# Attention stage: another order of matmuls and ScalarE copies, and edge blocks masked by a bias

## What was changed

Three things change in `attend`. GpSimd no longer masks edge blocks: ScalarE takes the exponentials of a slot in two pieces where a slot has both an inner part and an edge, and the edge piece has a bias per partition of -1e30 for the first 64 keys and 0 for the others. ScalarE's copies at a phase's start move behind its first exponentials: the row behind the first one, the output and the sums behind the second. And TensorE issues a maxima chunk before each head's scores instead of behind it.

```diff
     def is_fixed(w, piece):
         key, start, mid, end = piece
-        return key >= (w % UPB) * TPG or end > mid
+        return key >= (w % UPB) * TPG
...
+        edge_bias = sb("edge_bias", [P, 1])
...
-            pool.wait_ge(ones_set, 3)
+            for half, value in ((slice(0, BLOCK), NEG), (slice(BLOCK, P), 0.0)):
+                pool.wait_ge(ones_set, 3 + (value == 0.0))
+                pool.memset(edge_bias[half], value).then_inc(ones_set, 1)
+            pool.wait_ge(ones_set, 5)
...
-                    if key >= (w % UPB) * TPG:
-                        p = probs[gs % 4][:, :, start:start + P]
-                        pool.affine_select(out=p, in_=p, compare_op=ALU.is_ge, fill=0.0, base=0,
-                                           pattern=[[0, QPG], [1, P]], channel_multiplier=-1
-                                           ).then_inc(fix_done, 1)
-                    else:
-                        p = probs[gs % 4][:, :, mid:end]
-                        pool.affine_select(out=p, in_=p, compare_op=ALU.is_ge, fill=0.0, base=-BLOCK,
-                                           pattern=[[0, QPG], [0, end - mid]], channel_multiplier=1
-                                           ).then_inc(fix_done, 1)
+                    p = probs[gs % 4][:, :, start:start + P]
+                    pool.affine_select(out=p, in_=p, compare_op=ALU.is_ge, fill=0.0, base=0,
+                                       pattern=[[0, QPG], [1, P]], channel_multiplier=-1
+                                       ).then_inc(fix_done, 1)
...
                 for key, start, mid, end in pieces:
-                    last = act.activation(probs[gs % 4][:, h, start:end], ps_s[tile % 3][:, start:end], ACT.Exp)
+                    if mid > start:
+                        last = act.activation(probs[gs % 4][:, h, start:mid], ps_s[tile % 3][:, start:mid], ACT.Exp)
+                    if end > mid:
+                        last = act.activation(probs[gs % 4][:, h, mid:end], ps_s[tile % 3][:, mid:end], ACT.Exp,
+                                              bias=edge_bias[:])
                 last.then_inc(exp_done, 1)
 
+            act.wait_ge(ones_set, 5)
...
             for k, w in enumerate(unit_of):
-                if w > 0 and k == phase0[w]:
-                    out_o(w - 1)
-                if w > 0 and k == phase0[w] + 2:
-                    out_sum(w - 1)
-                for what, unit, _ in items_in[k]:
-                    if what == "row":
-                        row(unit)
                 for gs in slots_in[k + 1] if k + 1 < NPH else ():
                     for h in range(QPG):
                         exponents(gs, h)
+                        if h == 0:
+                            for what, unit, _ in items_in[k]:
+                                if what == "row":
+                                    row(unit)
+                        if h == 1 and w > 0 and k == phase0[w]:
+                            out_o(w - 1)
+                        if h == 1 and w > 0 and k == phase0[w] + 2:
+                            out_sum(w - 1)
...
                 for n, (gs, h) in enumerate(tiles):
-                    scores(gs, h)
-                    upto = (n + 1) * len(some) // len(tiles)
+                    upto = n * len(some) // len(tiles) + 1
                     maxima(some[done:upto])
                     done = upto
+                    scores(gs, h)
                 maxima(some[done:])
```

## The computation

```python
x = x + layernorm(attention(layernorm(x)))   # x: 2 x 2048 x 1024, float32
x = x + layernorm(ffn_with_top2_lora(layernorm(x)))

# attention: 32 heads of 32, 8 key/value heads (4 heads share one), rope, then
nb = seq_len // 64                             # blocks of 64
bmask = (kb <= qb) & ((qb - kb < 16) | ((kb + 1) % 8 == 0))
emask = np.kron(bmask, np.ones((64, 64), dtype=bool)) & (i[:, None] >= i[None, :])
scores = jnp.where(emask, jnp.einsum('bqhd,bkhd->bhqk', q, k) / 32, finfo.min)
ctx = jnp.einsum('bhqk,bkhd->bqhd', softmax(scores), v)
out = ctx @ w_dense.T + b_dense
```

## Where the time went without the edit

| | |
|---|---|
| Median of 3 runs | 3269.59 us (3269.51 to 3269.66) |
| The profiled execution | 3268.0 us, span 3266.3 us |
| TensorE busy in the span | 3136.1 us (96%) |
| VectorE, ScalarE, GpSimd busy in the span | 2073.7, 1352.6, 1735.2 us |
| 1300 to 1700 us (in the attention stage): TensorE, VectorE, ScalarE, GpSimd busy | 391.61, 270.27, 244.77, 319.23 of 400 us |
| TensorE's granted clock, 1300 to 1700 us | 1.00 |

### Its profile

How to read it: one execution, slowest core, us unless ns; L and a number is a source line. 1 busy time by engine, 2 the same in 40 slices (tenths; PEclk the granted TensorE clock), 3 DMA queues, 4 the chain that set the end, 5 groups by cost and what they waited for, 6 DMA issues and landing times. The chain is left out here.

```text
span 3266.3 us, 52620 instructions
## 1 busy us (share of the span) xinstructions
PE 3136.1 (96%) x18656; PEld 2174.2 (67%) x18656; DVE 2073.7 (63%) x5630; ACT 1352.6 (41%) x3047; POOL 1735.2 (53%) x1059
## 2 busy tenths in 40 slices
PE   7999999799999999999999999999879999999997
PEld 5888888555555555555555555555469999988886
DVE  7677765566666666666666666666435555555554
ACT  3222222156666566656666666666611111111121
POOL 2222222258887787878787878788812222222221
PEclk9999999799999999999999999999989999999998
DMA  5333332413212222222122221231152332222221
GB/s 177 117 125 126 117 110 84 124 30 81 64 34 71 73 57 59 60 68 67 51 57 67 74 64 37 68 80 38 55 186 85 88 84 78 78 78 78 78 78 39
DMA packets 214054, 260.03 MB, mean 80 GB/s; under 512 B 48160, under 2 KB 131616, under 8 KB 213792
## 3 DMA queue, kind: packets, MB, share of 16 engines
q1 hardware_dynamic: 213792, 256.68, 27.2%
HBM read 165.85 MB, written 90.24 MB: 78 GB/s over the span
## 5 line engine op out<-in xcount | busy, mean ns | idle before, releaser
L1019 ACT ACTIVATE probs<-ps_s 128x512 f32<-128x512 f32 (+3 forms) x2368 | 954.9, 500 | 472.3 <-PE ps_s L1131 466.1
L959 POOL TENSOR_TENSOR total<-total,probs 128x2048 f32<-128x2048 f32 (+6 forms) x288 | 809.4, 2811 | 33.1 <-POOL total L959 2.7
L1131 PE MATMUL ps_s<-qp,kp 97*128 97x512 f32 (+3 forms) x2368 | 778.6, 378 | 7.9 <-ACT probs L1019 3.9
L1131 PEld LDWEIGHTS ps_s<-qp,kp 97*128 97x128 f32 x2368 | 423.8, 191 | 383.9 <-ACT probs L1019 176.0
L1065 DVE CUSTOM_DVE_ANT_0 masked<-ps_d,mask_diag 128x512 bf16<-128x512 f32 (+2 forms) x678 | 427.3, 635 | 207.8 <-PE ps_d L1110 203.7
L1110 PE MATMUL ps_d<-kp,qp 96*128 96x512 f32 (+3 forms) x1360 | 514.9, 386 | 29.7 <-DMA ident_sb<-ident_dram 16.6
L1149 PE MATMUL ps_o<-probs,v_a 128*32 128x512 f32 (+6 forms) x4736 | 481.5, 494 | 21.8 <-POOL probs L935 13.1
L1068 DVE TENSOR_REDUCE part_max<-ps_d 128x1 f32<-128x512 f32 (+4 forms) x606 | 344.4, 572 | 112.2 <-PE ps_d L1110 103.5
L1345 POOL TENSOR_TENSOR rstd<-var_eps,minus_half_f 128x1 f32<-128x1 f32 x96 | 52.9, 551 | 549.9 <-DVE var_eps L1417 549.9
L1110 PEld LDWEIGHTS ps_d<-kp,qp 96*128 96x128 f32 x1360 | 260.9, 193 | 110.7 <-DVE part_max L1065 41.7
L329 POOL TENSOR_TENSOR swapped<-swapped,cos_sin 128x512 f32<-128x512 f32 x80 | 128.9, 1611 | 351.4 <-DVE swapped L418 351.4
(11 more groups left out here) (131 smaller groups left out, 5172.5 us busy)
## 6 DMA issues: line engine op xcount, KB each, us to landing
qp<-q_hi SPq DMA_DIRECT2D x128, 256.0 KB, 3.8
xin<-x_dram SPq DMA_DIRECT2D x32, 512.0 KB, 4.0
q_hi<-hi SPq DMA_DIRECT2D x64, 256.0 KB, 2.0
q_lo<-lo SPq DMA_DIRECT2D x64, 256.0 KB, 2.4
qp<-q_lo SPq DMA_DIRECT2D x64, 256.0 KB, 4.5
o_all<-o_sb SPq DMA_DIRECT2D x64, 256.0 KB, 2.2
ctx_t<-o_all SPq DMA_DIRECT2D x32, 512.0 KB, 6.2
inv<-inv_sums SPq DMA_DIRECT2D x128, 128.0 KB, 5.9
```

The lines of the kernel that those rows point to most:

```text
L959: pool.tensor_tensor(into[:, :, start:end], into[:, :, start:end], probs[gs % 4][:, :, start:end], ALU.add).then_inc(added, 1)
L1019: last = act.activation(probs[gs % 4][:, h, start:end], ps_s[tile % 3][:, start:end], ACT.Exp)
L1131: mm = pe.matmul(ps_s[tile % 3][:, start:end], kp[w // UPB % 2][0:3 * HD + 1, key * P:(key + 1) * P], qp[w % 4][0:3 * HD + 1, h, start:end ...
```

## On the chip

Run time stayed within half a per cent, up by 0.4%.

The changed kernel took 3282.87 us (median of 6 runs, 3278.3 to 3285.09), the kernel before 3269.62 us: a ratio of 1.004, 95% interval 1.003 to 1.005. It is slower by 13 us, where 3243 us, a gain, was forecast, with a range of 3203 to 3283. The profiled execution had a span of 3278.9 us; TensorE was granted its full clock in the attention stage, before and after.

A forecast was written before the change was run, and what follows sets the result against it. TensorE was taken to bound the attention stage, losing time to waits between its matmuls. 3269.6 - 8 (edge masks) - 74 (order) + 26 (row) + 25 (output copy) = about 3239 us, stated as 3243, range 3203 to 3283.

The forecast's parts named there:

- the gain of the new order: Attention phases: a maxima chunk ahead of the scores starts VectorE's reduction earlier; 0.15 us in each of 496 phases, 74 us gained.
- the cost of the late row: Row of maxima copied behind an exponential, while the third chunk behind it reuses its buffer; 0.4 us in 64 units, 26 us lost.
- The output copy: Moved behind two exponentials, it ends after the value matmuls needing it would start; 0.4 us in 63 units, 25 us lost.
- The edge masks: TensorE's attention-stage wait on GpSimd's edge masks, 7.7 us, goes as GpSimd masks no edge block; 8 us gained.
- ScalarE's additional pieces: 384 more short exponential pieces on ScalarE, charged nothing because it idles at every phase's start.
- strongest case for the other side: Two copies cost 0.6 to 0.7 us per unit (83 us), order gives 60, masks 8: 3285 us; slower given 0.23.

## Review

### Why the prediction was wrong

The main cause of the measured 13 us: ScalarE's copy of the row of maxima, moved behind the first exponential, holds one of the three PSUM banks that the maxima chunks use in turn. The third chunk behind it cannot start, and, TensorE taking its matmuls in order, neither can the scores and the value matmuls behind that chunk. With that copy alone put back the kernel took 3237.8 us instead of 3282.9: 45 us, more than the whole loss. What moves in the traces is the 63 phases with a row, 40.8 us longer than before in all with the late copy and 7.7 us shorter without.

The Trainium skill, "PSUM — Partial Sum Buffer", section Engine vs sequencer instructions, says that ScalarE's queue is strictly first in, first out and that matmuls start in program order. The trace of the changed kernel agrees: a row that was transposed at 1552.67 us was copied at 1553.91, behind the exponential that started at 1553.41, and behind the chunk that waited to 1554.21 the next scores started only at 1554.55.

Two steps of the prediction failed: the gain of the new order was read from one phase and taken for all 496, and the cost of the late row was worked out against the old schedule. Point by point:

- **The mechanism of the row was foreseen, its size was not.** The prediction gave the row's late copy 0.4 us in each of 64 units, 26 us; it measured 45 us, 0.7 us a row. The step that failed here is that the wait was worked out against the old schedule, where the third chunk came 1.17 us behind the row's transposition. The change's own new order asks for that chunk 0.93 us behind it, and TensorE reached it that soon when the copy was early. With the old order and no bias the late copy alone cost 14 us, less than was charged. In one and the same phase, read in four traces, the chunk came 0.26 us later by it in the old order (1.43 us behind the transposition instead of 1.17) and 0.61 us later in the changed kernel (1.54 instead of 0.93). The release moved too: on the mean of the phases with a row, the late copy ended 1.34 us behind the transposition in the old order and 1.60 us in the changed kernel, because the first exponential starts later behind a chunk and, in 45 of the 63, has an edge piece more. Parts of the change that were priced one by one made each other worse.

- **The output copy was foreseen, and charged too much.** The prediction took 25 us for a copy that now comes behind two exponentials and holds the next unit's first value matmuls. With it and the sums' copies put back 14 us came back. The direction and the wait are as forecast: the value matmuls start right where the copy ends, 0.4 us late. But they wait in 45 of the 63 units only, 17.0 us in all.

- **The order's gain was taken too large, and this is the largest error of the sum.** The prediction took 0.15 us in each of 496 phases, 74 us, from a phase in which the last chunk waits for VectorE. The new order alone gave 34.6 us, and with the edge masks moved as well, but the copies left in their place, the two gave 47 us. The step that failed here is to carry the gain of one phase to all. In the changed kernel the 255 phases with exactly five chunks and neither a row nor an output copy became 39.9 us shorter, 0.16 us each; the 93 with three or four chunks only 1.4 us in all. The size was right for the phase that was read, and wrong for the others. The trace of before shows what there was to win: TensorE's weight loads for chunks waited 69.5 us for VectorE in the 255 phases (25.5 us after), and not at all in the 61 with three chunks. In the 32 with four chunks they waited 7.0 us before and 8.9 us after; why the order did not help there is open. Part of the gain was also handed on: the waits for GpSimd's masks of the diagonal, 7.9 us before, were 17.1 us in the changed kernel.

- **The edge masks gave less than charged alone, and more in company.** 8 us were forecast from TensorE's waits on them; alone the bias gave 3.6 us (ratio 0.999, 0.998 to 0.9999), but 12.6 us on top of the new order, where those waits had grown to 21.7 us. ScalarE's additional pieces, which the prediction charged nothing, did not make the bias alone slower; with the row behind them they delay its copy, as said above.

- **The sum.** By measured terms: 47 us gained by the order and the bias, 45 us lost by the row, 14 us by the output and sums: 3269.6 - 47 + 45 + 14 = about 3282 us, against 3282.9 measured. The prediction's terms, 82 us gained and 51 lost, made 3239 us. Of the 43 us between the two sums, 35 lie in the gain of the order and the bias and 19 in the row; the output copy, 11 us cheaper than charged, hides part of that. The gain turned the sign: with 47 us in place of 82 the prediction's own losses would have made 3274 us, slower than before; with the row at 45 us and the gain left at 82 it would have been 3258 us, still faster. That the measured time lies inside the stated range, at its very end, is owed to the width of the range and not to the sum. The prediction's own strongest case for the other side, copies at 0.6 to 0.7 us each and less from the order, is nearly what came: its total of 83 us for the copies was too high (59 us), its 60 us for the order also.

Left open: why the phases in which a unit begins gain nothing from the order and the bias together even with the copies early (1.7 us longer in all), while the new order alone made them 5.7 us shorter; no run was made for it. The traces show that there was little to win, since chunks waited only 7.2 us for VectorE in these 63 phases before, and that with all copies early 16 of them wait for GpSimd's masks of the diagonal, 4.8 us in all, where the new order alone had no such wait.

### What to carry to other kernels

Before you move a copy that frees a bank to a place behind other work, look up who waits for that bank in its ring, and time both its next user and its release in the new schedule, not in the old one: with three banks, the third user behind the copy stands still, and everything behind it on an in-order engine. A gain per phase that was read from one phase holds for phases of that kind only; count those, here the ones with five chunks. And a small copy ahead of a chain of exponentials can be free, since ScalarE waits there for the first scores anyway.

### What the runs showed of the hardware

A bias read from memory, one value per partition, lengthens ScalarE's exponential. Groups of after, from 740 to 2310 us (line, engine, shapes, count, busy us, mean ns, idle):

```profile
L1018 ACT ACTIVATE probs<-ps_s 128x512 f32<-128x512 f32 x928 | 493.0, 605 | 266.6 <-PE ps_s L1135 260.2 <-POOL total L948 5.4
...
L1020 ACT ACTIVATE probs<-ps_s,edge_bias 128x512 f32<-128x512 f32 x60 | 36.3, 687 | 26.3 <-PE ps_s L1135 26.3
```

512 columns took 687 ns with the bias and 605 without, 82 ns more. In a chain of such exponentials the starts were 570 ns apart with the bias and 477 without (medians of the same trace), so the extra is not hidden behind the next one.

The Trainium skill, "ScalarE: Activation LUTs", section What ACT_TABLE_LOAD costs, gives about 93 ns for each operand of this kind. The 82 and 93 ns of this trace agree with it.

The profile names the releaser of a wait by the event that came last: of the waits of value matmuls on the output copy, 15 (6.1 us) carried its name and 29 (10.6 us) were put down to "issue"; both groups vanished when the copy was put back.
